# Two transformer layers on one core: output tiles turn their row halves in two sets of banks, a root from bits, and a new order

**Profiler page.** The page is one execution under the profiler, slowest core; times in us unless marked ns, Lnnn a source line. Parts: engine busy times, 40 slices in busy tenths (PEclk is TensorE's granted clock), DMA queues, the critical chain, the costliest instruction groups (busy, mean ns, idle before and its releaser), DMA issues.

```text
span 798.4 us, 18576 instructions
## 1 busy us (share of the span) xinstructions
PE 767.7 (96%) x7030; PEld 579.3 (73%) x7030; DVE 499.1 (63%) x1536; ACT 396.2 (50%) x595; POOL 404.7 (51%) x548
## 2 busy tenths in 40 slices
PE   8989999999999998998999999999999999999997
PEld 4767888776788876686776777678667777677674
DVE  7647866667676687655564769656475857474223
ACT  2444355466545456444564546454455545545431
POOL 4434454555655454464364545445478635555631
PEclk9999999999999999998999999999999999999999
DMA  6647247372646372654848384647758584843331
GB/s 227 196 132 202 75 147 157 107 172 83 142 124 144 110 158 95 128 175 89 195 113 192 112 176 153 130 132 155 196 147 215 116 207 149 151 137 97 94 107 53
DMA packets 71784, 113.49 MB, mean 142 GB/s; under 512 B 21128, under 2 KB 21128, under 8 KB 71688
## 3 DMA queue, kind: packets, MB, share of 16 engines
q1 hardware_dynamic: 67088, 103.92, 51.8%
q10 hardware_dynamic: 4608, 8.39, 2.9%
HBM read 86.78 MB, written 25.43 MB: 141 GB/s over the span
## 4 chain that ended last, share of the span: by engine, by line
PE 78%; DMA 7%; DVE 4%; SPq 4%; ACT 3%; issue 2%; POOL 0%; ACTq 0%; DVEq 0%; POOLq 0%
PE pair L1375 61%; PE pair L1517 6%; PE pair L1501 5%; PE pair L1483 5%; SPq L959 3%; DMA w_raw<-weights_in 3%; DMA k_op<-qk_scratch 2%; DVE pair L1318 2%; DMA o_scratch<-o_t 1%; PE pair L1387 1%; ACT p L1094 1%; PE pair L1394 1%; DVE gate L1280 1%; DMA context<-o_scratch 1%; DVE xt_lo L1246 0%
## 5 line engine op out<-in xcount | busy, mean ns | idle before, releaser
L1058 POOL TENSOR_TENSOR w_lo<-w_raw,w_hi 128x512 fp32r<-128x512 f32 x201 | 264.5, 1328 | 119.9 <-ACT w_hi L1101 113.4
L1318 DVE CUSTOM_DVE_ANT_0 pair<-pair,causal 128x128 f32<-128x128 f32 (+3 forms) x512 | 236.8, 521 | 77.2 <-PE pair L1483 77.0
L1081 POOL TENSOR_SCALAR_AFFINE_SELECT p<-p 128x256 f32<-128x256 f32 (+1 forms) x320 | 117.0, 389 | 257.1 <-ACT p L1094 256.6
L1094 ACT ACTIVATE p<-pair 128x1024 f32<-128x1024 f32 x160 | 164.2, 1026 | 150.1 <-PE pair L1501 141.1
L1375 PE MATMUL pair<-xt_hi,w_hi 64*128 64x512 f32 x1024 | 207.9, 397 | 7.0 <-DVE h L1289 3.3
L1375 PE MATMUL pair<-xt_lo,w_hi 64*128 64x512 f32 x1024 | 203.7, 388 | 0.0
L1375 PE MATMUL pair<-xt_hi,w_lo 64*128 64x512 f32 x1024 | 203.6, 388 | 0.0
L1101 ACT ACTIVATE w_hi<-w_raw 128x512 fp32r<-128x512 f32 x201 | 119.3, 626 | 37.4 <-PE pair L1375 19.4
L1375 PEld LDWEIGHTS pair<-xt_hi,w_hi 64*128 64x128 f32 x1024 | 99.4, 185 | 31.1 <-DVE h L1289 4.2
L1375 PEld LDWEIGHTS pair<-xt_hi,w_lo 64*128 64x128 f32 x1024 | 99.4, 184 | 18.5
L1375 PE MATMUL pair<-w_hi,h_hi 64*128 64x512 f32 x528 | 109.3, 410 | 3.4 <-issue 1.2
(11 more groups left out here) (78 smaller groups left out, 637.6 us busy)
## 6 DMA issues: line engine op xcount, KB each, us to landing
w_raw<-weights_in SPq DMA_DIRECT2D x201, 256.0 KB, 3.3
qk_scratch<-qk_parts SPq DMA_DIRECT2D x24, 512.0 KB, 3.4
q_op<-qk_scratch SPq DMA_DIRECT2D x96, 128.0 KB, 4.4
o_scratch<-o_t ACTq DMA_DIRECT2D x32, 256.0 KB, 3.6
k_op<-qk_scratch SPq DMA_DIRECT2D x48, 128.0 KB, 6.8
context<-o_scratch SPq DMA_DIRECT2D x16, 256.0 KB
inverse<-r_scratch SPq DMA_DIRECT2D x16, 256.0 KB
k_op<-k_scratch SPq DMA_DIRECT2D x48, 64.0 KB, 4.8
```

The costliest lines, as they stand in the source:

```text
L1058: pool.tensor_tensor(w_lo[:, c % SPLIT, :], w_raw[:, c % RAW, :], w_hi[:, c % SPLIT, :].bitcast(F32), ALU.subtract).then_inc(split_done, 1)
L1081: pool.affine_select(out=view, in_=view, compare_op=ALU.is_ge, fill=0.0, base=0, pattern=[[0, n], [1, P]] if n == 2 else [[1, P]], channel ...
L1094: act.activation(p32[:, j % PRING:j % PRING + 2, :], pairs[slot_of[n]][:, :, :], ACT.Exp, scale=SCALE).then_inc(exp_done, 1)
L1318: last = dve.tensor_tensor_reduce(out=bank[:, at:at + n], in0=bank[:, at:at + n], in1=causal[:, 512 - n:], scale=1.0, scalar=LOWEST, op0=A ...
```

**Old kernel.**

| what | value |
|---|---|
| time, median of 3 runs | 800.47 us (798.57 to 802.47) |
| span of the profiled execution | 798.4 us |
| TensorE busy | 767.7 us (96%) |
| VectorE, ScalarE, GpSimd busy | 499.1, 396.2, 404.7 us |
| mean granted TensorE clock | 0.993 of full speed |
| TensorE idle until an exponential (`p`) was there | 2.9 + 1.1 + 0.6 us |
| output products high-high, high-low, low-high: count, mean | 528 each; 410, 391, 391 ns |

**Reference program.**

```python
x = L0_attn_x                                   # (2, 512, 512)
xn = _layernorm(x, axis=-1)                     # (x - m) / sqrt(v + 1e-5)
x = x + _L0_attn_ref(xn, ...) + _L0_ffn_ref(xn, ...)   # ffn: rms norm, 1792 wide
xn = _layernorm(x, axis=-1)
x = x + _L1_attn_ref(xn, ...) + _L1_ffn_ref(xn, ...)   # ffn: 1376 wide
# attention: causal softmax(q k^T / 4) v, then @ Wo + bo
# ffn: (silu(xn @ gate.T) * (xn @ up.T)) @ down.T
```

**Change tried.**

1. In `v1` and `out` jobs each part runs in two groups of three matmul pairs. The four banks are dealt out anew: the first group writes the two banks of the first pair, the second those of the second pair. The second part's first group waits for the first part's first group only, and its second group for the first part's second group. The first bank pair is signalled as made one group ahead of the second; VectorE takes the tiles in that order.
2. In the second layer VectorE makes the inverse root itself, from the bits of the value and three Newton steps; ScalarE's square root is gone there.
3. `plan` has new constants; the lead by which attention steps may come between two parts holds for projections only; a product may be placed only once its x slot holds all four tiles of the layer and kind that it reads.

```diff
-PE_US = {... "vtr": 1.2, "v1": 1.38, "out": 1.38, "S": 0.25, "T": 0.25, ...}
+PE_US = {... 'vtr': 0.982, 'v1': 1.414, 'out': 1.353, 'S': 0.25, 'T': 0.252, ...}
-TRANSFER = 2.5
-QK_WRITE, QK_READ = 8.0, 8.0
-O_WRITE, O_READ = 4.0, 8.0
+TRANSFER = 3.865
+HALF_TILE = 0.69
+QK_WRITE, QK_READ = 5.889, 8.0
+O_WRITE, O_READ = 3.872, 6.995
...
-EARLY = 2.213
-LATE = 8.0
-LOAD_AHEAD = 25
+EARLY = 3.368
+LATE = 8.865
+LOAD_AHEAD = 29.489
...
-T_LATER = 1.08
-BETWEEN, BESIDE = 2.0, 0.0
-S_APART, T_APART = 2.0, 1.5
-LN_AT = (0.3, 0.3, 0.6, 0.6)
+T_LATER = 0.567
+BETWEEN = 2.298
+S_APART, T_APART = 1.795, 1.518
+LN_AT = (0.18, 0.32, 0.6, 0.74)
...
+    def filled(name, slot):
+        wanted = (name[1], "n" if name[1] == 0 and name[0] in "gu" else "x", TT)
+        return at("x", slot) if content.get(slot) == wanted else NEVER
...
+    def banks_in_order(ns):
+        return [(ns[t], i, 2 * i + t) for t in range(2) for i in range(2)]
...
-        lead = BETWEEN if unfinished else -BESIDE
+        lead = BETWEEN if unfinished and state["whole"] else 0.0
...
+            def inverse_root_from_bits(dst, value):
+                link(dve.tensor_scalar(dst.bitcast(I32), value.bitcast(I32), -0.5, ROOT_SEED, ALU.mult, ALU.add))
+                for step in range(3):
+                    link(dve.scalar_tensor_tensor(out=newton[:, :], in0=dst, scalar=-0.5, in1=dst,
+                                                  op0=ALU.mult, op1=ALU.mult))
+                    link(dve.tensor_tensor(newton[:, :], newton[:, :], value, ALU.mult))
+                    last = dve.scalar_tensor_tensor(out=dst, in0=newton[:, :], scalar=1.5, in1=dst,
+                                                    op0=ALU.add, op1=ALU.mult)
...
-                    banks = [bank_of(2 * ns[tt // 2] + tt % 2) for tt in range(TT)]
+                    banks = [bank_of(2 * ns[tt % 2] + tt // 2) for tt in range(TT)]
...
                     if part == 1:
-                        pe.wait_ge(turned_over, turn[ns])
+                        pe.wait_ge(turned_over, turn[ns] - 1)
                     else:
                         if first:
-                            for n in ns:
-                                wait_pair(n)
+                            wait_pair(ns[0])
...
-                    last = two_tiles(len(steps_of), lambda i: operands_at(here, i),
-                                     lambda i: operands_at(1 - here, i), True)
+                    last = two_tiles(3, lambda m: operands_at(here, 0, m), lambda m: operands_at(1 - here, 0, m), True)
+                    if part == 0:
+                        last.then_inc(turned_over, 1)
+                        if first:
+                            wait_pair(ns[1])
+                    else:
+                        if group_ends(s):
+                            last.then_inc(work_done, 1)
+                        pe.wait_ge(turned_over, turn[ns])
+                    last = two_tiles(3, lambda m: operands_at(here, 1, m), lambda m: operands_at(1 - here, 1, m), True)
```

More of the change, by code:

```diff
@@ L8 @@
 F32R = mybir.dt.float32r
+I32 = mybir.dt.int32
 BF16 = mybir.dt.bfloat16
@@ L35 @@
 LOWEST = -3.0e38
+ROOT_SEED = float(0x5F3759DF)
 def score_blocks(job):
@@ L81, in chunk_table @@
     return {n: i for i, n in enumerate(names)}
-PE_US = {"xtr": 0.75, "proj": 2.76, "vtr": 1.2, "v1": 1.38, "out": 1.38, "S": 0.25, "T": 0.25, "PV": 2.8, "busy": 2.5}
+PE_US = {'xtr': 0.75, 'proj': 2.76, 'vtr': 0.982, 'v1': 1.414, 'out': 1.353, 'S': 0.25, 'T': 0.252, 'PV': 2.8, 'busy': 2.5}
 ACT_US = {"whi": 0.53, "root": 1.6, "root2": 1.6, "xhi": 0.55, "qhi": 0.59,
           "tanh": 0.5, "exp": 0.92, "oev": 0.5, "hhi": 0.53, "oout": 0.45}
-DVE_US = {"stats": 3.2, "rstd": 1.1, "ms": 0.6, "rstd2": 1.2, "xn": 0.55, "xlo": 0.7, "qres": 0.68,
+DVE_US = {"stats": 3.2, "rstd": 1.1, "ms": 0.6, "rstd2": 1.2, "newton": 2.1, "xn": 0.55, "xlo": 0.7, "qres": 0.68,
           "vsum": 0.62, "vev": 0.62, "gsum": 0.61, "hmul": 0.61, "xadd": 0.62, "smax": 0.67, "mrow": 0.6,
           "recip": 0.45, "norm": 0.75, "hlo": 0.7}
-POOL_US = {"wlo": 1.27, "xbias": 1.25, "mask": 0.42}
+POOL_US = {'wlo': 1.27, 'xbias': 1.125, 'mask': 0.425}
 SP_US = {"wload": 0.43, "losave": 0.4, "loback": 0.4, "qkout": 0.4, "qkin": 2.5, "kin": 2.5, "mout": 0.8, "min": 0.8,
@@ L96 @@
 SIGNAL = {"pe": 0.22, "act": 0.16, "dve": 0.15, "pool": 0.1, "sp": 0.1}
-TRANSFER = 2.5
-QK_WRITE, QK_READ = 8.0, 8.0
-O_WRITE, O_READ = 4.0, 8.0
-R_WRITE, R_READ = 4.0, 5.0
+TRANSFER = 3.865
+HALF_TILE = 0.69
+QK_WRITE, QK_READ = 5.889, 8.0
+O_WRITE, O_READ = 3.872, 6.995
+R_WRITE, R_READ = 4.0, 4.847
 BIAS_READ = 8.0
-BIAS_APART = 8.0
-EARLY = 2.213
-LATE = 8.0
-LOAD_AHEAD = 25
+BIAS_APART = 9.804
+EARLY = 3.368
+LATE = 8.865
+LOAD_AHEAD = 29.489
 TAIL = 37.724
-O_AT = 10.5
+O_AT = 10.925
 QK_AT = 0
-VISIT_SPAN = 0.9
-T_LATER = 1.08
-PV_AT = 0.37
-BETWEEN, BESIDE = 2.0, 0.0
-S_APART, T_APART = 2.0, 1.5
-LN_AT = (0.3, 0.3, 0.6, 0.6)
+VISIT_SPAN = 0.928
+T_LATER = 0.567
+PV_AT = 0.356
+BETWEEN = 2.298
+S_APART, T_APART = 1.795, 1.518
+LN_AT = (0.18, 0.32, 0.6, 0.74)
 X_AT = (12.0, 18.351)
-Q_AT = 2.5
-OCTET_AT = (13.3, 15.8, 17.8, 18.45, 21.5, 23.8, 25.8, 27.8)
+Q_AT = 2.206
+OCTET_AT = (13.3, 15.8, 17.8, 18.45, 21.84, 23.8, 25.8, 27.8)
 SECOND_OCTET = 66.0
-HOLD = {2: 5.0, 3: 9.0}
-V_AT_STAGE = (13.949, 23.449)
+HOLD = {2: 4.4, 3: 8.3}
+V_AT_STAGE = (13.98, 22.95)
 NEAR = 0.05
@@ L143, in plan @@
     table = chunk_table()
-    state = {"t": 0.0, "chunk": 0, "pair": 0, "qk": 0, "hs": 0, "gate": 0, "xn": 0, "open": False}
+    state = {"t": 0.0, "chunk": 0, "pair": 0, "qk": 0, "hs": 0, "gate": 0, "xn": 0, "open": False, "whole": False}
     slot_free = [0.0] * SLOT_PAIRS
@@ L149, in plan @@
     waiting = {}
+    content = {}
     def gap(engine, ready, cost):
@@ L209, in at, with fill_slot @@
         return end.get(name if len(name) > 1 else name[0], NEVER)
+    def filled(name, slot):
+        wanted = (name[1], "n" if name[1] == 0 and name[0] in "gu" else "x", TT)
+        return at("x", slot) if content.get(slot) == wanted else NEVER
+    def fill_slot(slot, l, kind, tiles, done):
+        here = content.get(slot, (0, "", 0))
+        content[slot] = (l, kind, tiles + (here[2] if here[:2] == (l, kind) else 0))
+        end["x", slot] = done
     def after(*name):
@@ L240, in ln_stats @@
         stats = place("dve", max(ready, after("ln_scratch")), "stats", l, b)
+        if l:
+            end["stats", l, b, "x"] = end["ln_scratch"] = place("dve", stats, "newton", l, b)
+            return
         done = end["stats", l, b, "x"] = place("dve", place("act", stats, "root", l, b), "rstd", l, b)
@@ L261, in ln_tile @@
         hi = place("act", max(e, after("x_read", slot)), "xhi", g, kind, slot, tt)
-        done = end["x", slot] = place("dve", hi, "xlo", g, kind, slot, tt)
+        done = place("dve", hi, "xlo", g, kind, slot, tt)
+        fill_slot(slot, l, kind, 1, done)
         free_pair(n, done)
@@ L272, in ln_tile_ready, with proj_ready @@
         return max(free, gap("dve", ready, DVE_US["xn"]) + DVE_US["xn"] + SIGNAL["dve"])
-    def proj_ready(*xslots):
-        return max([pair_free(), chunk_ready(2)] + [at("x", s) for s in xslots])
+    def proj_ready(names, xslots):
+        return max([pair_free(), chunk_ready(2)] + [filled(name, s) for name, s in zip(names, xslots)])
     def proj(names, xslots, evacuate):
@@ L282, in proj @@
             end["used", c] = NEVER
-        pe_step(max([free] + [at("x", s) for s in xslots] + [end["split", c] for c in cs]),
+        pe_step(max([free] + [filled(name, s) for name, s in zip(names, xslots)] + [end["split", c] for c in cs]),
                 "proj", 0, n, cs, xslots)
@@ L292, in proj @@
         unfinished.append(second)
+        state["whole"] = True
     def qk_evacuate(g, e, kind, l, b, m, octet):
@@ L345, in v_job @@
         end["used", c] = NEVER
-        pe_step(max(free, at("x", xslot), end["split", c]), "v1", 0, c, ns, xslot, kt)
+        state["whole"] = False
+        pe_step(max(free, filled(("v", l), xslot), end["split", c]), "v1", 0, c, ns, xslot, kt)
         def second():
@@ L353, in second @@
             used = at("PV", 2 * QUADS - 1) if (l, b) == (1, 1) else 0.0
-            for n in ns:
-                for i in range(2):
-                    done = end["v", l, b] = place("dve", max(e, used, end["bv"]), "vsum", 2 * n + i,
-                                                  l, b, 2 * ns.index(n) + i)
+            for n, i, tt in banks_in_order(ns):
+                made = e - (HALF_TILE if n == ns[0] else 0.0)
+                done = end["v", l, b] = place("dve", max(made, used, end["bv"]), "vsum", 2 * n + i, l, b, tt)
                 free_pair(n, done)
@@ L368, in v_ready @@
             return NEVER
-        return max(0.0 if kt else two_free(), at("x", xslot), chunk_ready())
+        return max(0.0 if kt else two_free(), filled(("v", l), xslot), chunk_ready())
     def ffn_job(ph, xslot, f):
@@ L389, in ffn_ready @@
     def ffn_ready(ph, xslot, f):
```

(52 more changed lines are left out.)

**Outcome.** New time over old: 0.9694, so faster.

The changed kernel takes 775.04 us (median, 774.52 to 775.59) where the kernel before took 799.52 us in the same comparison (794.46 to 802.47): a ratio of 0.9694, with a 95% interval of 0.9654 to 0.9734. That is 24.5 us less, twice the 12 us that were forecast. The profiled execution spans 773.4 us. TensorE still makes the same 7030 matmuls.

The account below looks back on a forecast made before the run. The prediction took TensorE, busy 96% of the span, as the bound, so only its waits and late starts could yield gain. Terms 3.7 + 6 + 0.7 + 1.5 = 12 us, with the order at zero, gave 788.5 us, range 781 to 796.

Parts of the forecast that it names:

- TensorE sets the end, and its products stay: Whole kernel: TensorE is busy 96% of the span and keeps every product, so only waits or late starts can yield gain.
- Bare turns and the end: Row-half turns: eleven in the closing run give 3.7 us, about 18 others 6 us; the last residual adds 0.7 us.
- The stall of 1.19 us: Old order: one stall with half-speed products behind it, about 4 us with waits; may go or others come, counted zero.
- The root: Second-layer roots: two ScalarE table loads of 1.28 us each; 1.5 us of TensorE's 4.6 us exponential waits is due to them.
- The new order: Order of steps, the uncertain term: counted as zero, with 5 us either way.
- The way to the other side: Stricter rule on complete tiles and new positions open four stalls of some 4 us each, ending at 804 us; slower chance 0.04.

**Why the prediction was wrong.**

The direction was right and the size was half: 12 us were forecast (788.5 us, 781 to 796), 24.5 us came (775.04 us). The main cause of the outcome is two gains of about equal size that add up: the turn of the row halves in two sets of banks (10.1 us with that alone, 787.56 against 797.62 us) and the new order of the steps (9.5 us with that alone, 788.11 us). The root adds about 2 us, which is not sure. Against these runs of the kernel before (797.62 us) the three make 22.6 us; the 24.5 us are against other runs of it (799.52 us).

- **TensorE sets the end, and its products stay.** Right: 7030 matmuls in both, TensorE busy 97% of the new span.
- **Bare turns and the end: 3.7, 6 and 0.7 us, 10.4 in all.** A bare turn is a change of the row halves with no attention step in between. The mechanism and the size were right. The old order has 28 bare turns where 29 were estimated; each costs about 0.33 us (two distances of 0.45 and 0.34 us where 0.23 is usual), 9.2 us in all. With only the wait put back into the changed kernel it loses 8.2 us over 23 bare turns, 0.36 us each; other ways to compare the two give 0.30 to 0.45. From the last products' start to the end of the span it was 5.8 us and is 5.1. That the new turn alone brings just 10.1 us is luck in part, as the next point shows. The Trainium skill, "TensorEngine Tiling (Array Packing)", Restrictions and Gotchas, says that two row tiles cannot use one PSUM bank at the same time and that software must see to it. No run here breaks that rule; the traces show what keeping it costs: 0.45 us from start to start where the kernel waits, 0.22 us where another bank pair is written meanwhile.
- **One part of the turn was put in the wrong term.** The stall of 1.19 us before an output job in the middle of the run, with the half-speed products behind it, was counted with the order, at zero. With the new turn alone and the old order the job starts with two free banks and does not wait for four, and the products stay at full speed. In the two traces this place takes 3.3 us less, most of it clock; 2.5 us of more waits in all, for exponentials and for keys from memory, cancel most of that.
- **The root: 1.5 us, as waits for exponentials behind the table loads.** The size fits the 2 us measured, which is not sure; the mechanism is wrong. With the root back on ScalarE in the new order TensorE waits just as little for exponentials (0.7 us). What grows is the wait for an attention output that ScalarE brings after the loads, from 0.3 to 1.0 us, and the wait for the normalised x of the second batch, from 1.2 to 2.0 us, with products at half speed behind it in that trace. Most of the old waits for exponentials (4.6 us) belong to the order: with the new order alone, table loads and all, 0.3 us are left.
- **The new order: "I count it as zero, with 5 us either way".** This is the step that failed. It brought 9.5 us alone and 10.5 us on top of the new turn. With the new turn and the old root, at the same mean clock of 0.996, the new order's trace is 11.6 us shorter than the old order's, and 8.7 us of that are waits of TensorE (25.1 to 16.4 us), above all for exponentials, row maxima and keys. The 22.6 us of waits stood in the profile before; a term that decides over so much is not one of 5 us either way. The stretches with a low clock in that profile (4.8 us of work) are gone with the new order too, but executions at nearly full clock still lie about 11.5 us apart (796.76 and 797.62 us before, 786.32 and 785.04 us with the order alone), so the clock is not the main part.
- **The way to the other side: four new stalls, 804 us.** It did not come in the change. It does come when the order is disturbed: with one constant of the plan back at its old value the changed kernel takes 807.02 us, with 20 us more of waits and three stretches at a clock of 0.91. The rule on complete tiles opened no stall: a plan made without it has the same steps in the same order.

What stays open is which of the constants make the new order good. Two plans with a mixed set of constants (807.02 and 809.23 us) were worse than the kernel before and the changed one, so the one constant that was tried, the place of the transposed scores, does not bring the gain by itself.

**What to carry to other kernels.**

Where two halves of the array must exchange banks, order the work so that another bank set is written in between: a bare turn costs about 0.33 us here, and at two places a job that needs two banks at its start began at once where one that needs four waited 1.1 to 1.2 us. When a change replaces the order of a tightly packed program, take the waits of the engine that sets the end as the scale of what the order can win (9 of 25 us here), and give the term that width; a worse order can lose more than that. Freeze the order to price a change of the code: here two plans that differ in one constant lie 32 us apart.

**What the runs showed of the hardware.**

With the root back on ScalarE, one wait of TensorE of 2.01 us, for a normalised tile, was followed by products of 0.63 us instead of 0.39 us; with a wait of 1.19 us at that place the products kept full speed. With the new order alone the same wait of 2.01 us was followed by full speed too, so the length of one wait does not tell what the clock will do. Where the clock did fall, 0.8 us more of waiting made TensorE 2.3 us later, so such a saving can bring more than its own length, but not each time. Four table loads of 1.28 us each went from ScalarE, 5.1 us of its time, and the kernel gained about 2 us, which is not sure.
